# First turn's stack copies ahead of late loads and clears, and router products with padded weights on four column groups

## The edit

In turn 0 the copies into `k_stack` come first on GpSimd, and the loads of x and the context, the merging of the gate weights and the clears of the DRAM tables come behind them (the clears behind the whole of turn 0). On SyncE `wo` is loaded behind the `q_stack` copies, and the other late loads behind the two copies of the row maxima. The router's weights are padded with zeros from 16 to 32 columns and are now the stationary side: four products, one for each chunk of 128 features, write 32 partitions each. ScalarE copies the result to `lgT_sb` (the tile `arden`), and two products with a 0/1 matrix add up the chunks and turn the result to rows by experts. These two stand behind the gate products.

```diff
-        rw_sb = sb("rw_sb", [P, KC, E])
+        rw_sb = sb("rw_sb", [P, KC, HD])
+        chunk_sum = sb("chunk_sum", [P, E])
+        lgT_sb = arden
...
@@ sync @@
-            sp.wait_ge(first_in.sem, 11 * 16)
-            for dst, src in late:
-                sp.dma_start(dst, src).then_inc(late_in.sem, 16)
...
                     stack(sp, q_stack, qkT_hi, qkT_lo, None, q_in, (None, None, "lo"))
+                    if y is None:
+                        sp.wait_ge(first_in.sem, 11 * 16)
+                        sp.dma_start(wo_sb[:, :, :], wo).then_inc(first_in.sem, 16)
...
                     sp.dma_start(q_stack[97:98, :, :].bitcast(F32), m_lo[:, :].bitcast(F32)).then_inc(m_in.sem, 16)
+                    if y is None:
+                        for dst, src in late:
+                            sp.dma_start(dst, src).then_inc(late_in.sem, 16)
...
@@ gpsimd @@
                 if b is not None:
+                    if y is None:
+                        send_keys()
+                        load_context()
+                        merge_gates()
...
-                    wait(pool, t_ready, b, 0)
-                    wait(pool, qk_lo_done, b, 2, rest=rest)
-                    stack(pool, k_stack, qkT_hi, qkT_lo, KC, k_in, K_ROWS)
+                    if y is not None:
+                        send_keys()
...
             body(0, None, None, True)
+            clear_rows()
             body(1, 0, None, True)
...
@@ scalar, behind pass_through(1) @@
+                if w is not None:
+                    wait(act, lgT_ready, w, 1)
+                    nc.scalar.copy(lgT_sb[:, :], ps[:, 4, 0:S]).then_inc(lgT_done.sem, 1)
...
@@ vector @@
+            nc.vector.tensor_reduce(chunk_sum[:, :], id_sb[:, :].rearrange("p (j n) -> p n j", n=HD)[:, 0:E, :], AX.X, ALU.add)\
+                .then_inc(gwlo.sem, 1)
...
-                        lg = ps[:, 4, 0:ST * E].rearrange("p (t e) -> p t e", e=E)
+                        lg = ps[:, 4, S:S + ST * E].rearrange("p (t e) -> p t e", e=E)
...
@@ tensor @@
+                def route_chunks():
+                    wait(pe, x2T_done, w, 1)
+                    for c in range(KC):
+                        ins = nc.tensor.matmul(ps[HD * c:HD * c + HD, 4, 0:S], rw_sb[:, c, :], x2T[:, c, :], start=True, stop=True)
+                    ins.then_inc(lgT_ready.sem, 1)
+
                 def route():
-                    wait(pe, x2T_done, w, 1)
+                    wait(pe, lgT_done, w, 1)
                     for t in range(ST):
-                        for c in range(KC):
-                            ins = nc.tensor.matmul(ps[:, 4, E * t:E * t + E], x2T[:, c, P * t:P * t + P], rw_sb[:, c, :],
-                                                   start=c == 0, stop=c == KC - 1)
+                        ins = nc.tensor.matmul(ps[:, 4, S + E * t:S + E * t + E], lgT_sb[:, P * t:P * t + P], chunk_sum[:, :],
+                                               start=True, stop=True)
                     ins.then_inc(lg_ready.sem, 1)
...
                 if w is not None:
-                    route()
+                    route_chunks()
                 if y is not None:
                     gate_mm()
+                if w is not None:
+                    route()
                 if w is not None:
                     ug(0)
```

More of the change, by code:

```diff
@@ L252, in attention_and_mlstm @@
         ranks_of_turn = ps[:, 0, 0:2 * ST * E]
-        first_in, late_in = sig("first_in", 11 * 16), sig("late_in", 7 * 16)
+        first_in, late_in = sig("first_in", 11 * 16), sig("late_in", 6 * 16)
         wqkv_in = [sig(f"wqkv_in{c}", 16) for c in range(KC)]
@@ L307, in attention_and_mlstm @@
         lg_ready, lg_done = sig("lg_ready", 1), sig("lg_done", 1)
+        lgT_ready, lgT_done = sig("lgT_ready", 1), sig("lgT_done", 1)
         top_step, choice_done = sig("top_step", 5 + TOPK), sig("choice_done", 1)
@@ L364, in _ @@
                      (gb_sb[GR:GR + H, :], gate_b[1]), (gb_sb[GR + H:2 * GR, :], gate_b[1])]
-            late = [(wo_sb[:, :, :], wo), (rw_sb[:, :, :], router_w), (rb_sb[:, :], router_b.partition_broadcast(P)),
+            late = [(rw_sb[:, :, 0:E], router_w), (rb_sb[:, :], router_b.partition_broadcast(P)),
                     (lns_sb[:, :], ln_scale.partition_broadcast(P)),
@@ L370, in _ @@
                 sp.dma_start(wqkv_sb[:, c, :], wqkv[:, c, :]).then_inc(wqkv_in[c].sem, 16)
-            sp.wait_ge(consts.sem, 1)
+            sp.wait_ge(consts.sem, 2)
             for dst, src in first:
                 sp.dma_start(dst, src).then_inc(first_in.sem, 16)
-            sp.wait_ge(first_in.sem, 11 * 16)
-            for dst, src in late:
-                sp.dma_start(dst, src).then_inc(late_in.sem, 16)
             def body(b, y, w, more):
@@ L412, in _ @@
             nc.gpsimd.memset(gb_sb[:, :], 0.0).then_inc(consts.sem, 1)
+            nc.gpsimd.memset(rw_sb[:, :, :], 0.0).then_inc(consts.sem, 1)
             nc.gpsimd.memset(one_col[:, :, :], 0.0).then_inc(fills.sem, 1)
@@ L424, in _ @@
                 nc.gpsimd.memset(one_col[:, r, r:r + 1], 1.0).then_inc(pro.sem, 1)
[L425 to L436, removed]
@@ L437, in _ @@
-            pool.wait_ge(pro.sem, 2 + GQ)
[L439 to L444, removed]
+            pool.wait_ge(pro.sem, 2 + GQ)
@@ new lines, in load_context, with clear_rows @@
+            def load_context():
+                pool.dma_start(x_sb[:, :, :], x_v[0]).then_inc(x_in.sem, 16)
+                pool.dma_start(ctxT_sb[:, :, :], ctxT[0]).then_inc(ctxT_in.sem, 16)
+            def clear_rows():
+                pool.wait_ge(fills.sem, 4 + E * N // P // P)
+                pool.dma_start(ids_dram[0:E * N, :].rearrange("(p n) o -> p (n o)", p=P),
+                               no_pairs.rearrange("p j r two -> p (j r two)")).then_inc(ids_clear.sem, 16)
+                pool.dma_start(ids_dram[E * N:E * N + SPARE, :].rearrange("(o r) two -> o (r two)", o=1),
+                               no_pairs[0:1, :, :, :].rearrange("p j r two -> p (j r two)")).then_inc(ids_clear.sem, 16)
+                pool.dma_start(x2_dram[N:N + SPARE, :].rearrange("(j p) d -> p j d", p=P),
+                               no_rows.unsqueeze(1).to_broadcast([P, SPARE // P, D])).then_inc(ids_clear.sem, 16)
+                pool.dma_start(sum_dram[N:N + SPARE, :].rearrange("(j p) d -> p j d", p=P),
+                               no_rows.unsqueeze(1).to_broadcast([P, SPARE // P, D])).then_inc(ids_clear.sem, 16)
@@ new lines, in merge_gates @@
+            def merge_gates():
+                pool.wait_ge(first_in.sem, 11 * 16)
+                for g in range(2):
+                    for lo in (GR * g, GR * g + H):
+                        nc.gpsimd.tensor_copy(gw_f[:, 0:KC, lo:lo + H], gw_raw[:, 0:KC, g, :]).then_inc(gsum.sem, 1)
+                        nc.gpsimd.tensor_tensor(gw_f[:, KC:2 * KC, lo:lo + H], gw_raw[:, KC:2 * KC, g, :],
+                                                gw_raw[:, 2 * KC:3 * KC, g, :], ALU.add).then_inc(gsum.sem, 1)
@@ L466, in body, with send_keys @@
                     centre(y)
+                def send_keys():
+                    wait(pool, t_ready, b, 0)
+                    wait(pool, qk_lo_done, b, 2, rest=rest)
+                    stack(pool, k_stack, qkT_hi, qkT_lo, KC, k_in, K_ROWS)
                 if b is not None:
+                    if y is None:
+                        send_keys()
+                        load_context()
+                        merge_gates()
                     wait(pool, ctxT_in, b, 16)
@@ L685, in _ @@
             nc.vector.tensor_scalar(filled[:, :], iota_sb[:, 0:E], float(N), None, ALU.mult).then_inc(gwlo.sem, 1)
-            dve.wait_ge(gwlo.sem, 7)
+            dve.wait_ge(gwlo.sem, 8)
             nc.vector.tensor_scalar(row_p[:, :], row_p[:, :], -1.0, float(P - 1), ALU.mult, ALU.add).then_inc(gwlo.sem, 1)
             nc.vector.tensor_scalar(lo_sign[:, :], is_lo[:, :], 2.0, -1.0, ALU.mult, ALU.add).then_inc(gwlo.sem, 1)
-            dve.wait_ge(gwlo.sem, 9)
+            dve.wait_ge(gwlo.sem, 10)
             for t in range(ST):
                 nc.vector.tensor_scalar(token_f[:, t:t + 1], row_p[:, :], float(P * t), None, ALU.add).then_inc(gwlo.sem, 1)
-            dve.wait_ge(gwlo.sem, 11)
+            dve.wait_ge(gwlo.sem, 12)
             dve.wait_ge(pro.sem, 2 + GQ)
@@ L1105, in gate_mm @@
                     if w is None:
-                        pe.wait_ge(gwlo.sem, 12)
+                        pe.wait_ge(gwlo.sem, 13)
+                        pe.wait_ge(late_in.sem, 6 * 16)
                     n = 0
@@ L1184, in body @@
                         pe.wait_ge(first_in.sem, 11 * 16)
-                        pe.wait_ge(consts.sem, 3)
+                        pe.wait_ge(consts.sem, 4)
                     turn_qk()
@@ L1382, in body @@
                     if y is None:
-                        pe.wait_ge(late_in.sem, 7 * 16)
+                        pe.wait_ge(first_in.sem, 12 * 16)
                     for t in range(ST):
```

## What the kernel has to compute

```python
x = layernorm(x + attention(x, Wq, Wk, Wv, Wo))        # 16 heads, 4 key/value heads, rotary on half of each head
x = layernorm(x + mlstm(q=x, k=ctx, v=ctx, Wi, bi, Wf, bf, ln_scale))
logits = flat @ router_w.T                             # 4096 tokens x 512, 16 experts
_, topk_idx = top_k(logits + router_bias, 2)
topk_scores = softmax(logits) at topk_idx, divided by their sum
for e in range(16):
    h = silu(flat @ Wu[e]) * (flat @ Wg[e])
    out = out + combine[:, e:e + 1] * (h @ Wd[e])
out = out + silu(flat @ Su[0]) * (flat @ Sg[0]) @ Sd[0]
x = layernorm(x + out)
```

## Baseline

| what | value |
|---|---|
| median of 3 runs (lowest, highest) | 2019.02 us (2013.22, 2020.41) |
| the profiled execution, its span | 2020.32 us, 2018.8 us |
| PE busy | 1835.8 us (91%) |
| DVE busy | 1143.9 us (57%) |
| ACT busy | 644.5 us (32%) |
| POOL busy | 691.1 us (34%) |
| chain that ended last | PE 77%, DVE 11%, issue 4%, ACT 3%, DMA 2% |

### One profiled run, no edit

How to read it: one execution, slowest core, us unless ns; L and a number is a source line. 1 busy time by engine, 2 the same in 40 slices (tenths; PEclk the granted TensorE clock), 3 DMA queues, 4 the chain that set the end, 5 groups by cost and what they waited for, 6 DMA issues and landing times.

```text
span 2018.8 us, 35358 instructions
## 1 busy us (share of the span) xinstructions
PE 1835.8 (91%) x10992; PEld 1176.2 (58%) x10993; DVE 1143.9 (57%) x2407; ACT 644.5 (32%) x1355; POOL 691.1 (34%) x752
## 2 busy tenths in 40 slices
PE   3879999999999999999999999998789999999990
PEld 1556675766657576675766657576455444454440
DVE  1467766767677677767767676676432222222225
ACT  0142433335233352433435243342312212221224
POOL 4034232342423324232342423322224444444440
PEclk7789999999999999999999999998899999999995
DMA  8154342444424344242444424333415576656549
GB/s 283 43 119 113 59 122 73 93 113 92 122 63 102 89 100 121 62 122 73 92 114 92 122 56 109 82 85 73 147 43 129 111 187 171 126 120 145 93 74 342
DMA packets 151421, 225.94 MB, mean 112 GB/s; under 512 B 31889, under 2 KB 106641, under 8 KB 148817
## 3 DMA queue, kind: packets, MB, share of 16 engines
q1 hardware_dynamic: 102048, 132.94, 25.0%
q0 software_dynamic: 38112, 91.86, 19.9%
q10 hardware_dynamic: 11216, 0.61, 0.4%
HBM read 94.44 MB, written 48.57 MB: 71 GB/s over the span
## 4 chain that ended last, share of the span: by engine, by line
PE 77%; DVE 11%; issue 4%; ACT 3%; DMA 2%; SPq 1%; POOL 1%; DVEq 0%; ACTq 0%; POOLq 0%
PE ps L1606 14%; PE ps L1159 11%; PE ps L1097 8%; PE ps L1625 7%; PE ps L1386 6%; PE ps L1361 5%; PE ps L1245 4%; PE ps L1281 3%; PE ps L1350 3%; DVE arden L898 3%; PE ps L1228 3%; DVE smax L880 3%; PE ps L1111 2%; PE ps L1207 2%; PE ps L1594 2%
## 5 line engine op out<-in xcount | busy, mean ns | idle before, releaser
L1606 PE MATMUL ps<-ug_w,rowsT 128*128 x632 | 289.5, 601 | 8.0 <-SPq L1455 4.6
L489 POOL DMA_INDIRECT routed_ids<-pair_w,pos_w x64 | 64.1, 1001 | 453.8 <-DVE pair_w L776 409.4
L1606 PEld LDWEIGHTS ps<-ug_w,rowsT 128*128 128x128 f32 x632 | 121.5, 193 | 162.0 <-issue 162.0
L1495 POOL DMA_INDIRECT sum_rows<-y_sb,pairs x79 | 125.8, 1592 | 247.4 <-DVE y_sb L1573 125.1
L880 DVE TENSOR_REDUCE smax<-ps 128x2 f32<-128x512 f32 x256 | 163.5, 679 | 26.4 <-PE ps L1281 26.4
L1097 PE MATMUL ps<-wqkv_sb,xT_sb 128*128 128x256 f32 (+1 forms) x512 | 172.2, 489 | 6.0 <-DMA wqkv_sb<-in_wqkv 6.0
L898 DVE RECIPROCAL arden<-ps 128x256 f32<-128x256 f32 x64 | 112.5, 1758 | 114.2 <-PE ps L1350 104.6
L1561 DVE SCALAR_TENSOR_TENSOR silu<-tanh,ps 128x256 f32<-128x256 f32 x79 | 33.3, 421 | 249.8 <-ACT tanh L1516 249.8
L990 DVE SCALAR_TENSOR_TENSOR weighted<-ps,decay 128x384 f32<-128x384 f32 x256 | 140.1, 553 | 60.6 <-PE ps L1228 51.4
L633 ACT ACTIVATE decay<-ps,g_col 128x256 f32<-128x256 f32 x256 | 121.6, 475 | 137.8 <-PE ps L1209 100.6
L1281 PE MATMUL ps<-k_stack,q_stack 96*128 96x256 f32 x512 | 113.3, 326 | 41.8 <-DMA q_stack<-qkT_lo 25.8
(11 more groups left out here) (253 smaller groups left out, 3636.7 us busy)
## 6 DMA issues: line engine op xcount, KB each, us to landing
q_stack<-qkT_hi SPq DMA_DIRECT2D x128, 128.0 KB, 3.9
mk_stack<-ctxT_hi SPq DMA_DIRECT2D x128, 128.0 KB
mq_stack<-qkT_hi SPq DMA_DIRECT2D x128, 128.0 KB, 2.4
ug_w<-in_expert_ug SPq DMA_DIRECT2D x16, 1024.0 KB, 5.3
xT_sb<-in_xT SPq DMA_DIRECT2D x16, 512.0 KB, 3.2
x_sb<-in_x POOLq DMA_DIRECT2D x16, 512.0 KB, 3.8
ctxT_sb<-in_ctxT POOLq DMA_DIRECT2D x16, 512.0 KB, 3.9
ctx_sb<-in_ctx_in POOLq DMA_DIRECT2D x16, 512.0 KB, 7.7
```

Source lines behind the costliest of these rows:

```text
L1495: pool.indirect_dma_start(out=sum_dram, out_offset=bass.IndirectOffsetOnAxis(ap=tables.pairs[:, m, 0:1], axis=0), in_=y_sb[:, m % W, :], i ...
L1606: ins = nc.tensor.matmul(ps[:, 2 + k % 2, :], rowsT[:, k % 2, c, :], ug_w[:, bass.ds(slot, 1), c, :].rearrange("p o n -> p (o n)"), start= ...
```

## A guess before measuring

TensorE was taken as the bound, with 77% of the chain of waits; 14 us less for the start and 28 us more for 14 full turns at 2.0 us each gave 2019 - 14 + 28 = 2033 us, between 2003 and 2049.

## On the chip

Run time went up by 1.4%.

| what | before | after |
|---|---|---|
| median | 2017.53 us (2013.22 to 2020.41) | 2044.38 us (2041.94 to 2048.8) |
| span of the profiled execution | 2018.8 us | 2041.0 us |
| PE busy | 1835.8 us | 1823.3 us |
| DVE busy | 1143.9 us | 1128.6 us |
| chain that ended last: PE, DVE, ACT, issue | 77%, 11%, 3%, 4% | 70%, 15%, 6%, 5% |

The kernel became slower: the ratio after to before is 1.0136, with a 95% interval of 1.0118 to 1.0154. (The 2017.53 us are the median of before over all its runs, one more than the three told above.) TensorE is busy for 12.5 us less, and the span is 22.2 us longer. So the time went into waits.

A forecast was written before the change was run, and what follows sets the result against it.

The forecast's parts named there:

- The saving on TensorE: Router's products in each of 14 full turns: 1.7 us become about 0.45 plus 0.4 us, saving TensorE 0.8 us.
- The delay of the copy of q and k: ScalarE's copy, behind its exp and ln: 1.25 us later in a full turn, after using up 0.6 us to spare.
- the hold: Full turn: one-hot steps of VectorE held until GpSimd's 2.41 us subtraction ends, bringing the delay from 1.25 to 2.3 us.
- 14 us for turn 0's new order: Turn 0: scores start near 35 us instead of waiting for the low query copy landing at 49.0; 14 us less, once.
- The strongest way to the faster side: Top-two steps not held, later chain absorbed by slack, TensorE keeps 0.8 us a turn: 2019 - 14 - 11 = 1994 us.

## Looking back

### Why the prediction was right, and which of its sizes were not

**The direction and the cause.** The prediction forecast a slower kernel, because the logits now come behind the gate products, VectorE handles them ahead of the gates, and the delay runs through ScalarE's exp and ln and its copy of q and k to `hT`, for which the third part of the shared expert waits. That is the main cause of the measured outcome, and the runs show it. With the router's part alone the kernel took 2049.35 us beside 2019.10 us; with the same part and two gate steps of VectorE moved ahead of the top-two steps it took 2010.08 us. Nothing but the order of VectorE's program differs between these two, and it is worth 39.3 us (some 4 us of it are two turns in which TensorE's granted clock fell, in the profile of the slower one).

**The size of a turn.** The prediction took 2.0 us more for a full turn; measured are 2.13 us (86.65 to 88.78). The saving on TensorE was forecast as 0.8 us and is 0.77 us. The delay of the copy of q and k was forecast as 1.25 us by order alone and 2.3 us with VectorE held beside GpSimd's subtraction; the timelines show 2.02 us with the hold. With the hold taken off VectorE's conversion of the expert indices, by moving GpSimd's work behind it, a turn took 87.78 us: 1.0 us of the loss is the hold, 1.1 us the order. The prediction expected the one-hot steps to be held. It was the conversion ahead of them, which took 1.77 us instead of 0.17; against that, the second gate step, which GpSimd's cast had held before the change, went from 0.92 to 0.41 us. That the two together came near the 1.05 us forecast for the hold is in part luck.

The Trainium skill, "SBUF — State Buffer", section "Who interferes with whom", says that a VectorE cast can take the port pair that VectorE shares with GpSimd, and that whoever issued first then keeps the pair for its whole instruction while the other is blocked; a step with at most one SBUF input, outside the modes that use both ports, does not contend. By that rule the maximum step, with one SBUF input, goes on beside GpSimd's work, and the cast may not. The trace agrees: 0.18 us for a maximum at 629.26 with GpSimd's cast running from 628.81 to 629.85, and 1.77 us for the conversion beside the subtraction.

**The start, the term that was mis-sized.** The prediction gave 14 us for turn 0's new order. With this part alone the kernel gained 7.2 us (2011.88 us beside 2019.10). Two of its steps failed. The scores were to start near 35 us and started at 39.62, a lead of 9.4 us. The last copy into `q_stack` was issued by 32.7 us and they started 6.9 us behind that, where the prediction had named 3.9 us from issue to landing. That figure is the median landing of the high copies; for the low copies, of which this is one, the trace of before has 4.9 us. Besides, `wo` (issued at 32.76) and the loads of x and the context (32.69 and 33.44) were in flight with it; that they are the reason for the rest is read from the timeline and was not tried. And the loads and clears were to "move in stretches where nothing waits for them". They did not: the clears of the DRAM tables met the copies into `mq_stack` (the queries of the mLSTM) in turn 1, whose issue took 9.43 us instead of 5.15, and TensorE's wait for the gates in turn 1 rose from 8.35 to 16.15 us. With turn 0's new order alone and the clears issued in turn 0, that wait was 8.66 us, and the kernel took 2006.41 us, 5.5 us less than the 2011.88 with them behind turn 0 and 12.7 us less than the kernel before. So most of the missing gain was lost to where the clears had been put.

The Trainium skill, "DMA: Bandwidth & Descriptors", section "Issuing engines are not separate DMA queues", says that DMAs of SyncE and of GpSimd run on the same 16 DMA engines and interleave. This is what turn 1 shows: clears issued by GpSimd delay copies issued by SyncE, whose high parts landed 4.8 us after their issue instead of 2.4.

**The sum.** It was 2019 - 14 + 28 = 2033 us, in a range of 2003 to 2049; measured were 2044.38 us. With the measured terms it is 2019.1 - 7.2 + 30.3 = 2042.2 us. Seven of the eleven missing microseconds are the start's. The strongest way to the faster side, 1994 us, needed TensorE to keep its saving; it took another order on VectorE for that, and then a turn kept 0.57 us, not all of the 0.77.

**What stays open.** The router's part alone cost 30.3 us, and in its profile the 13 steps from turn 2 to turn 15 are 29.9 us longer than before; in the whole change they are 25.6 us longer, since no turn there was lengthened by the clock, as two were with the router's part alone, by 2.5 and 1.7 us. Beside the kernel before that was run with it, the whole change is 26.9 us slower and its two parts give 23.0; where the other 3.9 us come from was not found. How often the clock falls from run to run was not measured. The start alone gained 7.2 us in the median, while its lead at turn 2 was 3.0 us in the profile; in the profile of before, one later turn is longer by 1.0 us (87.65 us) than in the kernel with the new start alone, with a granted clock of 0.50 from 1249 to 1251 us, and the rest of the difference was not traced to a wait.

### What to carry to other kernels

When a product moves behind another on the engine that is the bottleneck, look at each in-order engine that reads both results: if its program still takes the late one first, everything behind it is delayed with it. Here a full turn took 88.8 us with the late result read first and 86.1 us with the early one read first, by the same products. Then look at what GpSimd runs beside the moved steps of VectorE: here a conversion of four numbers a partition was held until GpSimd's subtraction of 2.3 us had ended. Traffic taken out of one critical stretch has to be followed to where it goes, and placed where no copy that something waits for is under way.

### What the runs showed of the hardware

- Four float32 products with 32 stationary columns on four column groups, with 256 columns to stream, took 0.57 us from the first of them to the next product; four with 128 stationary columns and 256 to stream, those of the shared expert, took 1.72 us (621.82 to 623.54 in the kernel before).
- In the middle of a busy stretch the granted clock of TensorE could fall from 1.00 to 0.50 (1.2 GHz) for some 3 us, in some turns and not in their neighbours. With GpSimd's split of the context moved behind the top-two steps, this happened in eight of 13 steps, after 100 us at 1.00 with 94.40 us busy in the one looked at closely; in the kernel before it happened once, after 36 us (1210 to 1246) at 1.00 with 35.62 us busy. A turn with one such fall was 1.0 to 1.7 us longer.
- A conversion of four numbers a partition took 0.17 us alone, 1.77 us beside GpSimd's subtraction and 0.57 us when it began 1.87 us after that; beside the subtraction it ended both times within 0.05 us of the subtraction's end.
- With the 2.5 MB of clears that GpSimd had issued in flight, SyncE's eight copies took 9.43 us to issue instead of 5.15 us, and landed 4.8 us after their issue instead of 2.4: the traffic slowed the issuing as well as the landing.
